# Five attention layers and two mixtures of experts: three expert products of layer 2 split into rounded high and remaining low operands

## The diff under test

The weights of `e2a`, `e1a` and `e1b` are split once, in unit 16, into a rounded part (ScalarE) and the rest (VectorE, over the place of the full weight). In each unit GpSimd splits the turned normalised rows in the same way. Each fp32 product becomes three products of rounded operands at full width. Units 16 to 26 use three probability buffers; the fourth holds a weight. The steps that `product` cuts into strips change around these three. The scratch for GpSimd's DMA descriptors is given as 4096 bytes.

```diff
+SPLIT_EXPERTS = ("e2a", "e1a", "e1b")
+THREE_PROBS = range(2 * B, 3 * B + 3)
...
+        if u == 2 * B:
+            for n in range(len(SPLIT_EXPERTS)):
+                put(at(22 + n), OTHER, "expert parts", u, n)
...
         if step in ("max", "exp"):
             narrow.update(run if columns else ())
             run, columns = [], False
+        elif step in SPLIT_EXPERTS or (step == "Tf" and not columns):
+            run = []
...
+    HTF_PARTS = sb("hTf_parts", [P, 2, CC, S], F32R)
+    UP_HIGH = sb("up_high", [P, 2, 2, HID], F32R)
...
+    EXPERT_FULL = {"e2a": l1, "e1a": up1a, "e1b": up1b}
+    EXPERT_HIGH = {"e2a": UP_HIGH[:, 0, :, :], "e1a": UP_HIGH[:, 1, :, :], "e1b": probs_parts[:, 3, :, :]}
+    EXPERT_LOW = {"e2a": shared["w2_parts"][:, 0, :, :], "e1a": shared["w1_parts"][:, 1, :, :],
+                  "e1b": shared["hT_parts"][:, 3:5, :, :].rearrange("p a c s -> p a (c s)")}
...
+    def probs(u, p):
+
+        return (PAIRS * u + p) % 3 if u in THREE_PROBS else p % 4
...
+        def expert_parts(kind, u):
+
+            if u == 2 * B:
+                pe.wait_ge(*dve_step.at("expert low", kind))
+            full, high, low = EXPERT_FULL[kind], EXPERT_HIGH[kind], EXPERT_LOW[kind]
+            for part in range(2):
+                ps = bank(kind, u, part)
+                for j in range(2):
+                    at = slice((2 * part + j) * P, (2 * part + j + 1) * P)
+                    for k in range(CC):
+                        pe.matmul(ps[:, j, :], low[:, k, at], HTF_PARTS[:, 0, k, :], start=k == 0, stop=False)
+                        pe.matmul(ps[:, j, :], high[:, k, at], HTF_PARTS[:, 1, k, :], start=False, stop=False)
+                        mm = pe.matmul(ps[:, j, :], high[:, k, at], HTF_PARTS[:, 0, k, :], start=False, stop=k == CC - 1)
+                mm.then_inc(*bank_filled(kind, u, part))
...
             elif step == "e2a":
-                expert("e2a", u, l1, HTF, 2)
+                pe.wait_ge(*pool_step.at("hTf low", u))
+                expert_parts("e2a", u)
...
             elif step == "e1a":
-                expert("e1a", u, up1a, HTF, 2)
+                expert_parts("e1a", u)
             elif step == "e1b":
-                expert("e1b", u, up1b, HTF, 2)
+                expert_parts("e1b", u)
...
-            k = p % 2 if l == 4 else p % 4
+            k = p % 2 if l == 4 else probs(u, p)
...
+            elif step == "expert parts":
+                kind = SPLIT_EXPERTS[n]
+                dve.wait_ge(*act_step.at("expert high", kind))
+                dve.tensor_tensor(EXPERT_LOW[kind], EXPERT_FULL[kind], EXPERT_HIGH[kind], ALU.subtract)\
+                   .then_inc(*dve_step("expert low", kind))
...
-            if step == "x low" and u in PARTED:
+            if step == "Tf":
+                pool.wait_ge(*act_read.at("Tf", u))
+                pool.tensor_copy(HTF_PARTS[:, 0, :, :], HTF[:, :, :]).then_inc(*pool_step("hTf high", u))
+                pool.wait_ge(*pool_step.at("hTf high", u))
+                pool.tensor_tensor(HTF_PARTS[:, 1, :, :], HTF[:, :, :], HTF_PARTS[:, 0, :, :], ALU.subtract)\
+                    .then_inc(*pool_step("hTf low", u))
+            elif step == "x low" and u in PARTED:
...
-    program(bacc.Bacc("TRN2", target_bir_lowering=False, num_devices=1), arrays, known)
+    program(bacc.Bacc("TRN2", target_bir_lowering=False, num_devices=1, dynamic_dma_scratch_size=4096), arrays, known)
```

More of the change, by code:

```diff
@@ L102, in build @@
         sb = lambda name, shape, dt=F32: outer.enter_context(nc.sbuf_tensor(name, shape, dt))
-        shared = {"ident": sb("ident", [P, P]), "w1": sb("w1", [P, CC, DFF]), "w2": sb("w2", [P, DFF // P, C]),
+        shared = {"ident": sb("ident", [P, P])}
+        with nc.sbuf_tensor("w1_parts", [P, CC, 2, HID], F32R) as shared["w1_parts"]:
+            pass
+        shared["w1"] = sb("w1", [P, CC, DFF])
+        with nc.sbuf_tensor("w2_parts", [P, 2, 2, HID], F32R) as shared["w2_parts"]:
+            pass
+        shared["w2"] = sb("w2", [P, DFF // P, C])
+        shared |= {
                   "spare": sb("spare", [P, 16 * KEEP]), "last_rows": sb("last_rows", [P, TT, WIDE]), "h": sb("h", [P, TT, C]),
@@ L290, in attention_layers @@
     V = [sb(f"v{k}", [P, TT, VROWS]) for k in range(RING)]
+    probs_parts = under("probs_parts", [P, 4, 2, 2 * S])
     PR = sb("probs", [P, 5, 2, TT, S])
+    EXPERT_FULL = {"e2a": l1, "e1a": up1a, "e1b": up1b}
+    EXPERT_HIGH = {"e2a": UP_HIGH[:, 0, :, :], "e1a": UP_HIGH[:, 1, :, :], "e1b": probs_parts[:, 3, :, :]}
+    EXPERT_LOW = {"e2a": shared["w2_parts"][:, 0, :, :], "e1a": shared["w1_parts"][:, 1, :, :],
+                  "e1b": shared["hT_parts"][:, 3:5, :, :].rearrange("p a c s -> p a (c s)")}
     HT_HIGH, HT_LOW = [[shared["hT_parts"][:, 6 + 2 * k + n, :, :] for k in range(2)] for n in range(2)]
@@ L718, in mix_four @@
                     mm = pe.matmul(ps[32 * j:32 * j + 32, 0, q0:S], values(u, kt, 4 * g + j),
-                                   PR[:, (2 * g + j // 2) % 4, j % 2, kt, 0:S - q0], start=kt == 0, stop=kt == TT - 1)
+                                   PR[:, probs(u, 2 * g + j // 2), j % 2, kt, 0:S - q0], start=kt == 0, stop=kt == TT - 1)
             mm.then_inc(*bank_filled("o", u, g))
@@ L961, in exponentials @@
                     act.wait_ge(*through)
+            if k == 3 and u == THREE_PROBS[-1] + 1:
+                act.wait_ge(*bank_filled.at("e1b", 3 * B - 1, 1))
             if l == 4:
@@ L1020, in _ @@
                 act.activation(W_HIGH[kind], WEIGHT_OF[kind][:, :, :], ACT.Copy).then_inc(*act_step("weight high", l, kind))
+            elif step == "expert parts":
+                kind = SPLIT_EXPERTS[n]
+                act.wait_ge(experts_in, 16 * len(EXPERTS))
+                if kind == "e1b":
+                    act.wait_ge(*mixing(u - 1, PAIRS - 1))
+                act.activation(EXPERT_HIGH[kind], EXPERT_FULL[kind], ACT.Copy).then_inc(*act_step("expert high", kind))
             elif step == "x high" and u in PARTED:
@@ L1532, in _ @@
                 pool.wait_ge(*exped.at(u, n))
-                diagonal = PR[:, n % 4, :, :, 0:P].rearrange("p a k q -> p (a k) q")
+                diagonal = PR[:, probs(u, n), :, :, 0:P].rearrange("p a k q -> p (a k) q")
                 pool.affine_select(diagonal, diagonal, [[0, 2 * TT], [1, P]], ALU.is_ge, 0.0, base=0, channel_multiplier=-1)\
@@ L2177 @@
     known = {"pass": False}
-    program(bacc.Bacc("TRN2", target_bir_lowering=False, num_devices=1), arrays, known)
+    program(bacc.Bacc("TRN2", target_bir_lowering=False, num_devices=1, dynamic_dma_scratch_size=4096), arrays, known)
     known["pass"] = True
-    nc = program(bacc.Bacc("TRN2", target_bir_lowering=False, num_devices=1), arrays, known)
+    nc = program(bacc.Bacc("TRN2", target_bir_lowering=False, num_devices=1, dynamic_dma_scratch_size=4096), arrays, known)
     r = run_bass_kernel_spmd(nc, [{f"in_{k}": v for k, v in arrays.items()}], core_ids=[0])
```

## The program it belongs to

```python
xf = _rms(x, n2_w).reshape(-1, C)                       # normalised rows
...                                                     # weights of the two best of four experts
o0 = _gelu(xf @ e0_up.T) @ e0_down.T                    # e0
o1 = jax.nn.silu(xf @ e1_w1.T) * (xf @ e1_w2.T) @ e1_down.T   # e1a, e1b
o2 = _gelu(_gelu(_gelu(xf @ e2_l1.T) @ e2_l2.T) @ e2_l3.T) @ e2_l4.T   # e2a, e2b, e2c
o3 = _gelu(_gelu(xf @ e3_down.T) @ e3_up.T) @ e3_out.T  # e3a, e3b
moe = wts[:, 0:1] * o0 + wts[:, 1:2] * o1 + wts[:, 2:3] * o2 + wts[:, 3:4] * o3
```

## Where the time went without the edit

| | before |
|---|---|
| time, median of 3 (lowest to highest) | 1475.51 us (1475.17 to 1483.09) |
| profiled execution, its own time | 1476.44 us |
| span of its profile | 1474.7 us |
| TensorE matmul busy | 1357.1 us (92%), 16926 instructions |
| VectorE busy | 1025.0 us (70%) |
| ScalarE busy | 861.4 us (58%) |
| GpSimd busy | 549.1 us (37%) |

### Its profile

How to read it: one execution, slowest core, us unless ns; L and a number is a source line. 1 busy time by engine, 2 the same in 40 slices (tenths; PEclk the granted TensorE clock), 3 DMA queues, 4 the chain that set the end, 5 groups by cost and what they waited for, 6 DMA issues and landing times. The chain is left out here.

```text
span 1474.7 us, 41105 instructions
## 1 busy us (share of the span) xinstructions
PE 1357.1 (92%) x16926; PEld 957.6 (65%) x16926; DVE 1025.0 (70%) x2589; ACT 861.4 (58%) x1402; POOL 549.1 (37%) x727
## 2 busy tenths in 40 slices
PE   8999999999979999999999999988998877758997
PEld 5677656666656767667776676755655444438997
DVE  4577777767685556466563544686899999847896
ACT  1355666667556555464654646454557776636774
POOL 4146775623331121232222211341333443542766
PEclk8799999999999999999999999989999999878999
DMA  8589777755360312301011010143877544115451
GB/s 166 89 149 181 148 157 139 125 110 73 60 82 3 44 27 35 46 10 45 17 31 46 2 52 3 46 110 80 136 180 126 97 82 67 39 56 192 146 190 56
DMA packets 100297, 126.90 MB, mean 86 GB/s; under 512 B 7900, under 2 KB 90099, under 8 KB 97552
## 3 DMA queue, kind: packets, MB, share of 16 engines
q1 hardware_dynamic: 96496, 118.84, 39.8%
q0 software_dynamic: 2032, 4.24, 0.9%
q10 hardware_dynamic: 1584, 1.20, 0.3%
HBM read 51.10 MB, written 9.51 MB: 41 GB/s over the span
## 5 line engine op out<-in xcount | busy, mean ns | idle before, releaser
L972 ACT ACTIVATE probs<-eslot 128x1024 f32<-128x1024 f32 x188 | 192.6, 1025 | 105.6 <-PE eslot L703 104.4
L1534 POOL TENSOR_SCALAR_AFFINE_SELECT probs<-probs 128x512 f32<-128x512 f32 x128 | 82.5, 646 | 332.5 <-ACT probs L970 332.2
L674 PE MATMUL mslot<-stack 48*128 48x256 f32 (+2 forms) x1110 | 166.7, 337 | 37.8 <-DVE mx L1202 26.5
L674 PEld LDWEIGHTS mslot<-stack 48*128 48x128 f32 (+1 forms) x1110 | 99.7, 190 | 127.0 <-issue 61.7
L1191 DVE TENSOR_REDUCE mx_blocks<-mslot 128x3 f32<-128x384 f32 x214 | 114.7, 554 | 56.6 <-PE mslot L674 40.2
L1473 POOL TENSOR_SCALAR ave<-amv 128x2 f32<-128x2 f32 x64 | 23.6, 368 | 308.5 <-DVE amv L1109 267.0
L970 ACT ACTIVATE probs<-eslot 128x512 f32<-128x512 f32 (+1 forms) x256 | 111.7, 490 | 44.4 <-PE eslot L703 43.8
L703 PE MATMUL eslot<-stack 50*128 50x256 f32 (+1 forms) x1264 | 126.2, 276 | 6.5 <-ACT probs L972 3.5
L718 PE MATMUL bank<-probs,v 128*32 128x256 f32 (+1 forms) x2048 | 125.8, 364 | 2.2 <-POOL probs L1534 1.1
L1208 DVE TENSOR_REDUCE mx<-mslot 128x4 f32<-128x1024 f32 x64 | 78.1, 1221 | 69.9 <-PE mslot L674 69.3
L518 PE MATMUL bank<-slot_rows_sb,l 128*32 128x256 f32 x2048 | 113.8, 380 | 0.0
(11 more groups left out here) (279 smaller groups left out, 3409.0 us busy)
## 6 DMA issues: line engine op xcount, KB each, us to landing
stack<-split SPq DMA_DIRECT2D x192, 256.0 KB
w<-in_w SPq DMA_DIRECT2D x16, 1024.0 KB
stack<-split SPq DMA_DIRECT2D x96, 128.0 KB
slot_rows_sb<-in_proj SPq DMA_DIRECT2D x15, 256.0 KB, 4.7
slot_rows<-hTf SPq DMA_DIRECT2D x4, 650.0 KB, 4.8
slot_rows_sb<-slot_rows SPq DMA_DIRECT2D x4, 650.0 KB, 5.5
expert_rows<-slot_rows SPq DMA_DIRECT2D x8, 260.0 KB, 2.7
hT<-in_xT SPq DMA_DIRECT2D x8, 256.0 KB, 7.8
```

Of the source, the lines that this page charges most:

```text
L674: mm = pe.matmul(ps[:, first:first + m], queries(u, h, k)[:, qt * P:(qt + 1) * P], keys(u, h, k)[:, 0:m], start=clear, stop=clear or qt == ...
L972: e = act.activation(PR[:, k, :, :, :].rearrange("p a k q -> p (a k q)"), ps[:, :, :, :].rearrange("p a k q -> p (a k q)"), ACT.Exp, scale ...
L1534: pool.affine_select(diagonal, diagonal, [[0, 2 * TT], [1, P]], ALU.is_ge, 0.0, base=0, channel_multiplier=-1)\
```

## Measured

New time over old: 0.9957, so close to no change.

| | before | after |
|---|---|---|
| time, median of 20 (lowest to highest) | 1478.26 us (1473.38 to 1486.49) | 1471.23 us (1462.0 to 1479.76) |
| ratio, with its 95% interval | | 0.9957 [0.9942, 0.9972] |
| profiled execution, its own time | 1476.44 us | 1474.92 us |
| span of its profile | 1474.7 us | 1473.2 us |

What follows compares the result with a forecast made beforehand. The prediction took TensorE to bound the kernel where the change acts. Shorter products save 16.3 us, less 3 us for waits and switches, leaving 13.3 us: 1462 us, between 1455 and 1472.

Steps and rivals of the forecast that it cites:

- e2a: fp32 projection in each layer 2 unit: held TensorE for 3.56 us, forecast to take 2.88 us, saving 0.68 us.
- e1a: fp32 projection in each layer 2 unit: eight products replaced by 24 single-pass ones, forecast to save 0.68 us.
- e1b: Another fp32 projection in each layer 2 unit: eight products replaced by 24 single-pass ones, forecast to save 0.68 us.
- faster by over 0.5%: Outcome for the whole kernel's time against the kernel before, given a chance of 0.78.
- What bounds the kernel: Layer 2: TensorE is busy 40.00 of 40 us at clock 1.00, so work leaving its queue leaves the time.
- What the products save: Three projections per layer 2 unit: each falls from 3.56 to 2.88 us, saving 16.3 us over eight units.
- strips and full width cost the same: Products in layer 2 now at full width instead of in column strips should cost about the same.
- GpSimd's splitting of the rows hides: Each layer 2 unit: some 2.6 us of GpSimd work hides under other TensorE products.
- Three buffers are enough: Probability buffers: each pair's mix precedes, in TensorE's order, the scores needing its buffer again, so three suffice.
- The three splits of weights happen once: Preparing the weights of e2a, e1a and e1b: done one time, off TensorE's queue, with no time charged.
- The allowance of 3 us for waits and switches: Taken off the 16.3 us saved on TensorE's queue, leaving a gain of 13.3 us.

## Review

### Why the prediction was half right

The forecast was 1462 us: TensorE bounds layer 2, three products of rounded operands are shorter than one fp32 product, that is worth 16.3 us over eight units, and 3 us go to waits and switches. The kernel measured 1471.23 us, inside the range of 1455 to 1472, but the gain over the kernel before was 6.4 us and not 13.3 us, and "faster by over 0.5%", which had a chance of 0.78, did not come. That the time lies in the range is owed to the range's width: 1472 us would have been a gain of only 3.5 us on the 1475.51 us from which it was reckoned. The main cause of the gain is the shorter products, 14.2 us of TensorE's time in layer 2. Two terms make it small: the products were taken to save 2.1 us more than they do, and the passage from layer 1 into layer 2, where the weights are split, became longer, by 6.4 us in the profile of the change and by 4.8 us on the mean of four profiles with these splits. TensorE worked there at 1.2 GHz for 16.6 us, where it had for 3.4 us.

- **What bounds the kernel: right.** TensorE stays busy for 40.00 of 40 us in both stretches of layer 2, at a granted clock of 1.00, and what its queue lost there shortened the units: seven of them together went from 439.6 to 429.1 us.
- **What the products save: right in kind, 15% too large.** The step was 0.68 us for each projection, from one e2a that held TensorE for 3.56 us and an estimate of 2.88 us. The 21 projections of seven units took 73.40 us from start to start before and 60.95 us after, 3.50 and 2.90 us each, so 0.59 us were saved. Two of the three stood in strips of 32 columns before, and those took 6.93 us for the pair, 3.47 us each, less than the full-width e2a of 3.56 us from which all three were costed; that strips and full width cost the same did not hold. Eight units save 14.2 us, not 16.3.
- **GpSimd's splitting of the rows hides: right.** It takes 1.92 us per unit, and with seven of eight of these splits left out the kernel stood at a ratio of 0.9954, against 0.9957 for the change itself.
- **Three buffers are enough: right.** With four again the ratio was 0.9960, against 0.9957.
- **"The three splits of weights happen once": the step that failed.** They do, but the sum put no price on them. Each takes VectorE 1.22 us, and they stand at the passage from layer 1 to layer 2, where TensorE waits on VectorE's chain. The second one waited 1.08 us for ScalarE behind exponentials, and the maxima of a unit stood behind it: TensorE's wait for these grew from 0.77 to 2.76 us, and the granted clock over the passage fell from 0.95 to 0.78. With the second and third split eight and nine slots later the passage took 34.4 us again, the wait was 0.34 us, and the kernel took 1468.76 us, a ratio of 0.9930 [0.9907, 0.9953] against the change's 0.9957 [0.9942, 0.9972]; these overlap, so the passage and the clock show the effect, and the kernel's time alone does not. The mean granted clock of all runs was 0.9699 before, 0.9674 after and 0.9698 with the two splits late. With all the additions and the fp32 products of before, the kernel was 4.1 us slower than before, and its passage took 41.2 us.
- **The allowance of 3 us for waits and switches: right for the steady units, but nothing in it for the passage.** The units lose about 2.7 us of their 14.2: the seven steady ones went 10.5 us shorter, and the stretch behind them, with two more of the projections, 1.0 us (55.9 to 54.9), 11.5 in all. Of the 2.7 us 0.6 is the first e2a, which lies in the passage. The waits that appear are for VectorE's maxima and for ScalarE. They do not come from the added work, for they are absent when that runs beside the old products. A reading of the trace, not tested by itself: the routing of the experts on VectorE waits for ScalarE's exponential of the gate, which stands behind the activation of e2a; that chain starts with e2a and did not shorten, so TensorE, now earlier, meets the maxima behind it.

The sum with the measured terms: 14.2 for the products, less 2.7 in the steady units and the first e2a, less 4.8 at the passage (the mean of four profiles against two) gives 6.7 us; the ratio gives 6.4 us, between 4.1 and 8.6. The agreement is closer than single profiles warrant.

How much of the passage's lengthening is the splits' doing is not settled. Its length goes by the clock: over the six profiles TensorE was busy at 1.2 GHz in it for 3.4 to 16.8 us, and the length less half of that is 32.6 to 33.2 us in each, with a wait of 0.34 us as with one of 2.76 us. So the longer wait costs by way of the clock. The low stretch right behind the wait for the maxima holds 5.1 to 6.7 us of busy time in the four kernels with all splits at the passage and none in the two others; half of it, 2.6 to 3.4 us, is an estimate of what the splits cost. The low stretch behind a later wait, for the normalised rows, stands in five of the six, two of them without the splits, and holds from none to 10.2 us in the four with them; no run shows its length to be theirs. With 2.6 to 3.4 us at the passage the sum is 8 to 9 us, at the upper end of the interval. What may take up the rest is a start that is 1.3 to 2.2 us later in all five profiles with the change than in the one of before; its cause was not tested.

The lower stretches show the clock. TensorE alone (length, busy, granted clock, DMA share, GB/s), kernel before:

```profile
424.00:431.00 7.00, 6.39 (x76) 1.00 0.45 81
431.00:438.00 7.00, 3.60 (x32) 0.76 1.15 143
```

kernel after:

```profile
421.64:428.00 6.36, 3.65 (x39) 0.77 0.01 1
428.00:435.00 7.00, 6.96 (x78) 0.63 0.02 7
435.00:442.00 7.00, 3.85 (x28) 1.00 0.85 126
442.00:450.00 8.00, 7.97 (x58) 0.59 0.69 86
```

with the second and third split late:

```profile
429.00:436.00 7.00, 6.94 (x83) 1.00 0.35 70
436.00:443.00 7.00, 3.06 (x28) 0.80 1.17 141
```

After the change, the stretch from 428.00 follows the wait of 2.76 us and has TensorE busy for 6.96 of 7.00 us at 0.63, so mostly at 1.2 GHz; the one from 442.00 follows another wait, of 3.19 us for the normalised rows, and stands at 0.59. The clock was already down at 421.64, behind a wait of 1.89 us for a reciprocal on VectorE and ahead of the second split; before the change that wait was 1.90 us and the clock stayed at 1.00. So not all of the fall in this profile is the splits' doing. Where the maxima came with a wait of 0.77 or 0.34 us, the stretch behind them stands at 1.00. The Trainium skill, "TensorE: Matmul & The Clock Gate", section "What's actually happening", says that the default state of the array is throttled and that activity releases it, between 1.2 and 2.4 GHz. The trace agrees: the low stretches follow idle time, and the steady units, with TensorE busy, stand at 1.00.

### What to carry to other kernels

Work that happens once is not cheap because it is small: splits of 1.2 us each, on VectorE ahead of what TensorE was waiting for, cost some 3 of the 14 us won (an estimate from the profiles), and they cost it by way of TensorE's clock, in a stretch where TensorE waits anyway. Put one-time preparation where the bounding engine has long work queued; here eight and nine slots later brought the passage back to its length. Read the granted clock of a stretch before pricing its waits. And when a product is shortened, ask which chain started with it and ends in the same engine: it may become the new wait.

### What the runs showed of the hardware

Three products of rounded operands cost 0.83 of one fp32 product (2.90 against 3.50 us for eight). A rounded product starts 0.12 us after the last one; an fp32 product in strips takes 3.47 / 8 = 0.434 us, one at full width 3.56 / 8 = 0.445 us. The Trainium skill, "FP8 and Floating Point Precision", section "TensorE Precision Notes", says that true fp32 goes through the array in four passes. By that, if a rounded product is one pass, a quarter would be saved, and a pass of the fp32 product in strips would take 0.108 us, an estimate; the trace agrees in direction and shows a sixth.
